# Cross-attention scores from split queries and keys in three rounded passes, with shorter rings and new orders

### What does this kernel compute?

```python
DEPTH, DIM, HEADS, DIM_HEAD, MLP, CTX = 4, 256, 16, 64, 1024, 192   # x (16, 112, 256), context (16, 375, 192)

def _mha(q, k, v):
    attn = jax.nn.softmax(jnp.einsum('bhqd,bhkd->bhqk', q, k) * SCALE, axis=-1)
    out = jnp.einsum('bhqk,bhkd->bhqd', attn, v)
    ...
for i in range(DEPTH):
    ...
    h = _ln(x, ln2_g[i], ln2_b[i])
    q = h @ w_q[i]
    k, v = jnp.split(context @ w_kv[i], 2, axis=-1)
    ca = _mha(_heads(q), _heads(k), _heads(v)) @ w_ca_o[i] + b_ca_o[i]
    x = ca + x
    ...
```

### Which lines change?

The cross-attention scores are computed like the products with weights: ScalarE writes a rounded high part of every query and key tile, VectorE subtracts it from the PSUM value to make the low part, and TensorE adds three float32r passes for each head, the two heads alternating, with 376 columns in place of 375. The probability ring goes from 7 to 5; the reciprocals are taken in place; plain and rounded names of a buffer lie over one another. All order lists are new. As counted in them, jobs of VectorE go from 30 to 64 for the keys, 8 to 16 for the queries, 26 to 18 for the transposed probabilities ("t"), 68 to 56 for the low parts of weight blocks ("wl", the other 12 go to GpSimd, 13 to 25), 23 to 19 for values, 16 to 13 for self-attention values and 11 to 9 for "st". ScalarE goes from 34 to 64 for keys, 8 to 16 for queries, 38 to 46 for "t", 25 to 29 for values, 0 to 3 for self-attention values and 5 to 7 for "st".

```diff
-K_RING, P_RING = 5, 7
+K_RING, P_RING = 5, 5
...
 PE_WORDS = (
...
-    "v.0.1.0:4 v.0.1.2:1 turn.1.0:3 turn.1.1:6 v.0.1.1:7 q.0.0:0 q.0.1:2 s.0.0:0 s.0.1:4 s.0.2:2 k.0.4:6 q.0.2:7 "
-    "k.0.6:1 k.0.7:0 k.0.5:2 kr.0.2 kr.0.3 s.0.3:4 s.0.4:6 k.0.8:2 q.0.3:3 t.0.0:4 t.0.1:0 k.0.9:6 t.0.2:2 t.0.4:0 "
-    "t.0.3:6 s.0.5:4 s.0.6:2 p.0.0:6 p.0.1 p.0.2 s.0.7:0 s.0.8:4 s.0.9:2 p.0.3 p.0.4:7 k.0.11:0 k.0.10:1 t.0.6:2 "
...
+    "v.0.1.2:6 v.0.1.3:1 turn.1.0:5 turn.1.1:3 v.0.1.1:0 q.0.0:7 q.0.1:3 s.0.0:0 s.0.1:4 q.0.2:7 k.0.5:3 k.0.4:2 "
+    "s.0.2:0 kr.0.2 s.0.3:6 k.0.6:5 k.0.7:4 kr.0.3 s.0.4:2 q.0.3:0 k.0.9:1 t.0.1:6 t.0.0:4 k.0.8:3 t.0.4:6 t.0.2:4 "
+    "t.0.3:0 p.0.0:6 p.0.1 s.0.5:4 s.0.6:2 p.0.2 p.0.3 s.0.7:0 p.0.4:7 s.0.8:4 s.0.9:2 k.0.12:6 k.0.10:1 k.0.11:0 "
...
+    def both(plain, rounded, shape):
+
+        at = -(-nc.sbuf_base // 32) * 32
+        of = sb(rounded, shape, F32R)
+        return nc.alloc_sbuf_tensor_at(plain, shape, F32, offset=at), of
...
-    qT = sb("qT", [128, HP, T2])
-    kT = sb("kT", [128, HP, T2])
+    (qT, qh), (kT, ql) = both("qT", "q_high", [128, HP, T2]), both("kT", "q_low", [128, HP, T2])
     VC = sb("values", [128, B, KT * INNER])
-    KX = sb("keys", [128, K_RING, SP])
+    kraw, KXh = both("keys_raw", "keys_high", [128, K_RING, SP])
+    KXl = sb("keys_low", [128, K_RING, SP], F32R)
...
# TensorE, scores
-                    for a in range(2):
-                        rows, ks = slice(64 * a, 64 * a + 64), (l * 2 * HP + p) % K_RING
-                        last = nc.tensor.matmul(ps[0:T, bank + a, 0:S], qT[rows, h2, b * T:(b + 1) * T], KX[rows, ks, 0:S],
-                                                start=True, stop=True)
+                    ks, tt = (l * 2 * HP + p) % K_RING, slice(b * T, (b + 1) * T)
+                    for n, (query, keys) in enumerate(((qh, KXh), (qh, KXl), (ql, KXh))):
+                        for a in range(2):
+                            rows = slice(64 * a, 64 * a + 64)
+                            last = nc.tensor.matmul(ps[0:T, bank + a, 0:SP], query[rows, h2, tt], keys[rows, ks, :],
+                                                    start=n == 0, stop=n == 2)
...
# ScalarE, queries and keys
-                    nc.scalar.activation(qT[:, 2 * j:2 * j + 2, :].rearrange("p a t -> p (a t)"), o[:, 0:2 * T2], ACT.Copy,
-                                         scale=-SCALE).then_inc(freeing(job), 1)
+                    nc.scalar.activation(qh[:, 2 * j:2 * j + 2, :].rearrange("p a t -> p (a t)"), o[:, 0:2 * T2], ACT.Copy,
+                                         scale=-SCALE).then_inc(q_high, 1)
...
-                    copy(KX[:, (l * 2 * HP + hp) % K_RING, :], o[:, 0:SP]).then_inc(freeing(job), 1)
+                    copy(KXh[:, (l * 2 * HP + hp) % K_RING, :], o[:, 0:SP]).then_inc(k_high, 1)
...
# VectorE, queries and keys
-                    dve.wait_ge(ready[kind], PE_NTH[job])
-                    nc.vector.tensor_scalar(qT[:, 2 * j:2 * j + 2, :].rearrange("p a t -> p (a t)"), o[:, 0:2 * T2], -SCALE,
-                                            None, ALU.mult).then_inc(freeing(job), 1)
+                    dve.wait_ge(q_high, ACT_NTH[job])
+                    cc = slice(2 * j, 2 * j + 2)
+                    nc.vector.scalar_tensor_tensor(ql[:, cc, :].rearrange("p a t -> p (a t)"), o[:, 0:2 * T2], -SCALE,
+                                                   qh[:, cc, :].rearrange("p a t -> p (a t)").bitcast(F32), ALU.mult, ALU.subtract) \
+                        .then_inc(freeing(job), 1)
...
-                    await_product(dve, job)
-                    nc.vector.tensor_copy(KX[:, (l * 2 * HP + hp) % K_RING, :], o[:, 0:SP]).then_inc(freeing(job), 1)
+                    dve.wait_ge(k_high, ACT_NTH[job])
+                    ks = (l * 2 * HP + hp) % K_RING
+                    nc.vector.tensor_tensor(KXl[:, ks, :], o[:, 0:SP], KXh[:, ks, :].bitcast(F32), ALU.subtract) \
+                        .then_inc(freeing(job), 1)
```

More of the change, by code:

```diff
@@ L386, in xattn_program @@
     WH = sb("w_high", [128, SLOTS, BLK], F32R)
-    low_at = -(-nc.sbuf_base // 32) * 32
-    WL = sb("w_low", [128, SLOTS, BLK], F32R)
-    RAW = nc.alloc_sbuf_tensor_at("w_raw", [128, SLOTS, BLK], F32, offset=low_at)
+    RAW, WL = both("w_raw", "w_low", [128, SLOTS, BLK])
     hTh = sb("hT_high", [128, 2, T2], F32R)
@@ L397, in xattn_program @@
     mhalf = sb("minus_half", [T, 1])
-    warm = sb("warm", [T, 1])
+    warm = sb("warm", [T, 2 * L + 1])
     RW = sb("event_rows", [128, 2, 3, D])
-    qT = sb("qT", [128, HP, T2])
-    kT = sb("kT", [128, HP, T2])
+    (qT, qh), (kT, ql) = both("qT", "q_high", [128, HP, T2]), both("kT", "q_low", [128, HP, T2])
     VC = sb("values", [128, B, KT * INNER])
-    KX = sb("keys", [128, K_RING, SP])
+    kraw, KXh = both("keys_raw", "keys_high", [128, K_RING, SP])
+    KXl = sb("keys_low", [128, K_RING, SP], F32R)
     CT = sb("ctxT", [128, B, 3, SP], F32R)
@@ L408, in xattn_program @@
     rs = sb("row_sums", [T, P_RING, 8])
-    rinv = sb("row_sums_inv", [T, P_RING, 8])
     sqeps = sb("row_sums_squared_eps", [T, B])
@@ L413, in xattn_program @@
     ident = sb("ident", [128, 128])
-    cols = sb("vec_cols", [128, NCOLS])
-    hcols = sb("half_cols", [128, 2])
+    cols = sb("vec_cols", [128, NCOLS + 2])
+    hcols = cols[:, NCOLS:NCOLS + 2]
     VS = VC[0:T, 1, 0:2 * INNER].rearrange("p (b n) -> p b n", b=B)
@@ L438, in xattn_program @@
     rp, hh = kT[:, 4:6, :], kT[:, 6:8, :]
-    kx = KX[:, :, :].rearrange("p r s -> p (r s)")
+    kx = kraw[:, :, :].rearrange("p r s -> p (r s)")
     hT = kx[:, BLK:BLK + 2 * T2].rearrange("p (k t) -> p k t", k=2)
@@ L454, in xattn_program @@
     freed = sems("freed", 8)
+    q_high, k_high = sem("q_high"), sem("k_high")
     max_ready, sums_inverted, probs_scaled = sem("max_ready"), sem("sums_inverted"), sem("probs_scaled")
@@ L517, in _ @@
                 elif kind == "cols":
-                    sp.dma_start(cols[:, :], cols_in).then_inc(cols_loaded, 16)
+                    sp.dma_start(cols[:, 0:NCOLS], cols_in).then_inc(cols_loaded, 16)
                 elif kind == "ctx":
@@ L1082, in _ @@
                 elif kind == "warm":
-                    nc.scalar.activation(warm[:, :], mhalf[:, :], {"Gelu": ACT.Gelu, "Exp": ACT.Exp}[job[1]])
+                    n = ACT_NTH[job] - 1
+                    nc.scalar.activation(warm[:, n:n + 1], mhalf[:, :], {"Gelu": ACT.Gelu, "Exp": ACT.Exp}[job[1]])
                 elif kind == "tT":
@@ L1219, in _ @@
                     await_freed(dve, turned_job(job))
-                    nc.vector.reciprocal(rinv[:, slot, 0:heads], rs[:, slot, 0:heads]).then_inc(sums_inverted, 1)
+                    nc.vector.reciprocal(rs[:, slot, 0:heads], rs[:, slot, 0:heads]).then_inc(sums_inverted, 1)
                 elif kind == "sn":
@@ L1224, in _ @@
                     p = P[0:T, slot, :].rearrange("p (h t) -> p h t", h=8)
-                    nc.vector.tensor_tensor(p, p, rinv[:, slot, :].unsqueeze(2).broadcast_to([T, 8, T]), ALU.mult) \
+                    nc.vector.tensor_tensor(p, p, rs[:, slot, :].unsqueeze(2).broadcast_to([T, 8, T]), ALU.mult) \
                         .then_inc(probs_scaled, 1)
@@ L1231, in _ @@
                         p = P[0:T, slot, a * SP:a * SP + S]
-                        last = nc.vector.tensor_scalar(p, p, rinv[:, slot, a:a + 1], None, ALU.mult)
+                        last = nc.vector.tensor_scalar(p, p, rs[:, slot, a:a + 1], None, ALU.mult)
                     last.then_inc(probs_scaled, 1)
@@ L1266, in _ @@
                         dve.wait_ge(cols_loaded, 16)
-                        nc.vector.tensor_scalar(hcols[:, :], cols[:, L1_V + 2:L1_V + 4], 0.5, None, ALU.mult)
+                        nc.vector.tensor_scalar(hcols, cols[:, L1_V + 2:L1_V + 4], 0.5, None, ALU.mult)
                     await_freed(dve, ("f", l, j))
```

### What does the profiler show before the change?

The page is one execution under the profiler, slowest core; times in us unless marked ns, Lnnn a source line. Parts: engine busy times, 40 slices in busy tenths (PEclk is TensorE's granted clock), DMA queues, the critical chain, the costliest instruction groups (busy, mean ns, idle before and its releaser), DMA issues.

```text
span 513.6 us, 12616 instructions; the slowest of 8 cores (510.3 to 513.6 us)
## 1 busy us (share of the span) xinstructions
PE 499.5 (97%) x4276; PEld 429.2 (84%) x4276; DVE 418.3 (81%) x817; ACT 327.2 (64%) x868; POOL 86.2 (17%) x116
## 2 busy tenths in 40 slices
PE   7989999999999999999999999999999999999994
PEld 6878978889898877888998978878998978789983
DVE  3879788888889879887898789897789888886565
ACT  5659568785588567792549567763578468864241
POOL 1102330006100140002130434004003010003211
PEclk9999999999999999999999999999999999999999
DMA  8892072104405160302515151212245016200100
GB/s 188 233 267 99 1 233 83 42 3 150 162 31 207 29 231 2 124 1 84 187 47 179 68 207 43 70 60 92 70 165 165 2 54 221 73 2 2 55 1 20
DMA packets 15311, 50.73 MB, mean 99 GB/s; under 512 B 1888, under 2 KB 2496, under 8 KB 15248
## 3 DMA queue, kind: packets, MB, share of 16 engines
q1 hardware_dynamic: 13568, 45.40, 26.8%
q10 hardware_dynamic: 1680, 4.52, 2.7%
HBM read 49.68 MB, written 0.23 MB: 97 GB/s over the span
## 4 chain that ended last, share of the span: by engine, by line
PE 89%; DMA 4%; DVE 3%; issue 2%; ACT 1%; SPq 0%; POOLq 0%; DVEq 0%; ACTq 0%
PE ps L616 12%; PE ps L602 9%; PE ps L843 9%; PE ps L604 8%; PE ps L603 8%; PE ps L867 7%; PE ps L655 5%; PE ps L656 5%; PE ps L661 5%; DMA w_raw<-weights 4%; PE ps L736 3%; PE ps L759 3%; PE ps L636 2%; PE ps L622 2%; PE ps L719 2%
## 5 line engine op out<-in xcount | busy, mean ns | idle before, releaser
L966 ACT ACTIVATE probs<-ps,minus_max 112x112 f32<-112x112 f32 (+1 forms) x258 | 116.2, 486 | 28.2 <-DVE minus_max L1214 20.7
L960 ACT ACTIVATE w_high<-w_raw 128x1024 fp32r<-128x1024 f32 (+2 forms) x87 | 86.8, 1016 | 16.8 <-DMA w_raw<-weights 16.7
L1150 DVE TENSOR_TENSOR w_low<-w_raw,w_high 128x1024 fp32r<-128x1024 f32 (+1 forms) x70 | 83.9, 1211 | 6.8 <-ACT w_high L960 6.8
L564 POOL TENSOR_TENSOR rstd<-var_eps,minus_half 112x1 f32<-112x1 f32 x30 | 19.8, 660 | 305.8 <-DVE var_eps L1128 305.8
L1214 DVE TENSOR_REDUCE minus_max<-ps 112x2 f32<-112x750 f32 x64 | 58.3, 932 | 11.8 <-PE ps L843 11.4
L655 PE MATMUL ps<-hT_high,w_high 128*128 128x224 f32 x256 | 65.0, 280 | 0.6 <-DVE kT L1201 0.4
L616 PEld LDWEIGHTS ps<-ident,probs 112*125 112x125 f32 (+1 forms) x518 | 58.9, 175 | 7.6 <-issue 5.3
L616 PE MATMUL ps<-ident,probs 112*125 112x112 f32 (+1 forms) x518 | 64.5, 272 | 0.1
L656 PE MATMUL ps<-hT_high,w_low 128*128 128x224 f32 x256 | 63.8, 274 | 0.0
L578 POOL TENSOR_TENSOR w_low<-w_raw,w_high 128x256 fp32r<-128x256 f32 x52 | 43.9, 876 | 108.5 <-ACT w_high L960 105.3
L966 ACT ACTIVATION_READ_ACCUMULATOR probs<-ps,minus_max 112x1 f32 x258 | 58.6, 228 | 0.0
(11 more groups left out here) (136 smaller groups left out, 1061.9 us busy)
## 6 DMA issues: line engine op xcount, KB each, us to landing
w_raw<-weights SPq DMA_DIRECT2D x81, 512.0 KB, 5.5
event_rows<-rows ACTq DMA_DIRECT2D x11, 336.0 KB, 3.9
w_raw<-weights SPq DMA_DIRECT2D x3, 256.0 KB, 5.3
event_rows<-rows SPq DMA_DIRECT2D x2, 336.0 KB, 9.8
w_raw<-weights SPq DMA_DIRECT2D x3, 128.0 KB, 5.0
event_rows<-rows ACTq DMA_DIRECT2D x1, 384.0 KB, 3.9
values<-ctx_t SPq DMA_DIRECT2D x2, 188.0 KB, 3.9
values<-rows ACTq DMA_DIRECT2D x1, 336.0 KB, 3.3
```

The lines of the kernel that those rows point to most:

```text
L960: return nc.scalar.activation(o, i, ACT.Copy)
L966: last = nc.scalar.activation(p, s, ACT.Exp, bias=least, scale=scale, accum_out=total)
L1150: return nc.vector.tensor_tensor(WL[p, slot, cc], raw[slot][p, cc], WH[p, slot, cc].bitcast(F32), ALU.subtract)
```

### How long did it take before?

| what | value |
|---|---|
| time before, median of 3 | 516.73 us (515.73 to 573.34) |
| the profiled execution's own time | 515.18 us |
| span of its slowest core (core 2) | 513.6 us; cores 510.3 to 513.6 |
| mean granted TensorE clock | 0.998 (core 2) |
| busy, share of span: TensorE | 499.5 us, 97% |
| TensorE weight load (overlaps) | 429.2 us, 84% |
| VectorE | 418.3 us, 81% |
| ScalarE | 327.2 us, 64% |
| GpSimd | 86.2 us, 17% |
| chain that ended last, by engine | TensorE 89%, DMA 4%, VectorE 3%, issue 2%, ScalarE 1% |

### What happened to the run time?

The kernel now needs 1.6% more time.

| what | before | after |
|---|---|---|
| time, median of 6 runs | 516.84 us | 524.30 us |
| ratio of the runs | | 1.016, 95% interval 1.0133 to 1.0188 |
| the profiled execution's own time | 515.18 us | 524.62 us |
| span of its slowest core | 513.6 us | 522.9 us |
| span of its median core | 511.8 us | 518.2 us |

What follows compares the result with a forecast made beforehand. The prediction took TensorE to bound the kernel where the change acts, in layer 1's cross-attention. From 516.7 us it took 10 us of gain and added 1.5 us for waits: about 508 us, range 499 to 516.

Steps and rivals of the forecast that it cites:

- What bounds the kernel: In layer 1's cross-attention TensorE was taken as the bound: busy all 40.00 us, VectorE 34.97, ScalarE 29.54.
- The gain of the passes: Cross-attention scores on TensorE: a job costs 0.57 us, a gain of 0.15 us for each of 64, about 10 us.
- The price of the new orders: Whole kernel: 1 to 2 us taken back for waits that appear, with VectorE nearly full and fewer softmaxes under way.
- VectorE's load stays near 418 us: VectorE, whole kernel: added key (18 us) and query jobs (some 5) offset by weight blocks (14.5) and others (about 10) lost.
- The way to the other side: All four cross-attention stages: VectorE and short ring limit, TensorE waits some 5 us each, 527 us; slower by over 2%: 0.07.

### Why was the prediction wrong?

The prediction said 508 us, with 499 to 516 as its range; the kernel took 524.3 us. The main cause is the new orders: with the old score arithmetic put back and no low parts made, the new orders, with their shorter probability ring of 5, took 527.2 us against 516.5, a loss of 10.8 us, while the three passes alone in the old orders took 512.2, a gain of about 5. Making the low parts cost about 4 us more. The prediction had the gain, twice too large, and put 1 to 2 us against all the rest.

**What bounds the kernel: right for the layer that was read.** In the cross-attention of layer 1 TensorE is full before and after (40.00 and 39.86 of 40 us). In the four cross-attention stages together, from the first score job to 8 us behind the last, TensorE idled 0.3 us before the change and 6.0 us after it (2.7, 0.5, 1.8 and 1.0 us, mean of the cores), so the one stage that was read was the one that changed least.

**The gain of the passes, 0.15 us per job, 10 us: about twice too large.** It was worked out as three passes of 0.17 us and 0.06 to 0.1 us of entry, 0.57 us in all, against 0.72. In the trace a run of n score jobs takes 0.19 + 0.51 n us in three passes and 0.19 + 0.63 n us as plain float32 (0.70, 1.21 and 1.73 us against 0.82, 1.45 and 2.08), so entering and leaving the 64-row form costs 0.19 us and the gain is 0.12 us per job, 7.5 us in all. With the passes alone, in the old orders and with VectorE's load unchanged, the ratio was 0.989 and TensorE was busy 4.6 us less, 0.07 us per job: products of 64 rows took 6.2 us less, and 1.6 us came back on full products elsewhere.

**The price of the new orders, 1 to 2 us: the step that failed.** It was set as an allowance for waits, without reading the orders. They cost in three ways.

First, changes of form. TensorE goes between full products, products of 64 rows (scores) and products of 64 columns (values) 167 times in place of 140, as value and score jobs alternate more. The same products in the new orders kept TensorE busy for 504.8 us against 499.4, 0.20 us for each further change; in three passes, 499.4 us (with two waits repaired) against 494.8 in the old orders, 0.17 us. An extra product of 8 columns, put 32 times into the kernel before, cost 0.27 us more each time with 64 rows than with 128: 0.14 us per change by itself. Of the 27 further changes 23 are between value and score products, which no run priced alone; in the trace the last value product ahead of a score job holds TensorE for 0.19 us, against 0.05 us between value products, the same 0.14 us. At that price 27 changes are 3.8 us, an estimate; the rest of the 5 us is put down to them and not shown. Together they cancel what the passes gave. The Trainium skill, "TensorEngine Tiling (Array Packing)", Key Properties, states that "Changing tiling mode (not just tile) drains the TensorE"; the traces agree in that each change has a price, 0.14 to 0.20 us here. That the ring of 5 forces the alternation is read from the rule in the code (score job 13 may only start after value job 8, in place of 6) and was not shown: a ring of 7 with jobs grouped, 23 changes fewer, brought 8 us of new waits and hid the effect.

Second, a wait. ScalarE's list has a weight block of the next layer ahead of a copy of probabilities; it stood 2.79 us in front of that block's DMA, and TensorE waited 2.8 us. Around and behind the wait TensorE ran 3.4 to 6.8 us at half clock on seven of eight cores. With that one block moved back, this wait and its half clock were gone on all cores, the median core's span fell from 518.2 to 514.9 us, and the ratio from 1.016 to 1.010.

Third, a core that falls behind. On some cores one low-part subtraction of a weight block took VectorE 4.02 us in place of 1.28 while GpSimd ran eight subtractions of its own; the query low parts came late, TensorE waited 2.2 us and fell to half clock. The metric is the slowest core, so this counts though it struck only two of eight cores in the profiled execution: core 3 was 4.7 us behind the median core. Core 0, which it struck too, was not behind; it alone had kept full clock near 85 us, and it lacked a wait of 1.2 us that core 3 had near 162 us. With this subtraction given to GpSimd as well as the weight block moved, the slowest core was 1.4 us behind in place of 4.4 (medians over the executions), and the time 518.1 us against 515.2 for the kernel before, 1.005 in place of 1.010. The orders bring this about and not the low parts of queries and keys: with none of those made, the same subtraction stood for 5.35 to 5.36 us on three cores. The Trainium skill, "SBUF — State Buffer", section "SBUF: two separate sides", describes the port pair that VectorE and GpSimd share as "an exclusive lock, not a bandwidth split"; that agrees with the trace, as the GpSimd subtraction beside VectorE's in the end took 1.76 us in place of 0.73, with the addition that on core 3 VectorE stood through four GpSimd instructions of 0.72 to 0.73 us, not one.

**VectorE's load stays near 418 us: right, but the total did not tell the cost.** It was 420.6 us. It did not show which instruction stood in front of which. Leaving out all 80 low-part subtractions of queries and keys (33 and 10 us of VectorE's work) moved the ratio from 1.016 to 1.008, about 4 us or half of the loss, of which the median core's span shows 1.1 us (518.4 to 517.3, medians over the executions).

**The way to the other side** was given as VectorE and the short ring stalling TensorE for 5 us in each of the four stages, 527 us, with a chance of 0.07 for slower by over 2%. The time came near 527, but not that way: TensorE idled 2.7, 0.5, 1.8 and 1.0 us in the four stages, and the orders' changes of form, half clock behind two single waits and the slowest core did the rest. Of the two long waits, one was ScalarE's and one VectorE's.

What stays open is the last 3 us of idle time in the kernel with both repairs (518.1 us), which, apart from 1.9 us before the first product, lie in waits of up to 1.0 us spread over the run; a full account of the 4 us that the low parts cost; what of the orders' cost comes from the ring of 5 and from ScalarE's larger share of the copies; and why full products took 1.6 us longer when only the passes were changed.

### What carries over to other kernels?

A change that comes with new instruction orders has to be priced by the orders: count in the lists how often TensorE goes between full, half-row and half-column products, and look at each in-order engine for a job that waits on a DMA ahead of one that TensorE needs. Price a job by the time from its start to the start of the next work, in the place where it stands: here entering and leaving the 64-row form cost 0.19 us whether one job or three stood between. Grouping such jobs saves changes of form, but in the one run that did it, with the ring of 7, the scores waited for PSUM banks and the time rose by 2%. Read the stages one by one: the stage that was read here was the one that hardly changed. Where VectorE and GpSimd both work on SBUF, keep long subtractions of either away from a copy that TensorE waits for.

### What did the hardware show beyond what was expected?

- A change between full and 64-row products costs TensorE 0.14 us (8 columns wide, 32 times there and back: 0.27 us each), and 0.17 to 0.20 us on average in this kernel, if all of TensorE's further busy time in the new orders is put down to the changes.
- With a wait of 2.0 to 3.0 us near 85 us, seven of eight cores ran 3.4 or 6.8 us at half clock (1.2 in place of 2.4 GHz) around it or behind it; with waits of up to 1.5 us earlier in the same execution, and 1.9 us before the first product, none did. Core 0 kept full clock through its 2.6 us wait at 85 us and lost it at the 2.2 us wait near 303 us. With the new orders and the old scores four of eight cores kept full clock through that wait.
- One VectorE subtraction of 1.28 us stood for 4.02, 4.70 and 5.36 us beside GpSimd subtractions, on some cores of a run and not on others.
- A float32 score job of 375 columns (0.63 us behind another of its kind) and three float32r passes of 376 (0.51 us) differ by 0.12 us, by the starts of runs of one, two and three jobs: 0.82, 1.45 and 2.08 us against 0.70, 1.21 and 1.73 us.
